# Graph layer: queries beside values, mix in two banks, additions between chunk sums

**Trace summary.** The page is one execution under the profiler, slowest core; times in us unless marked ns, Lnnn a source line. Parts: engine busy times, 40 slices in busy tenths (PEclk is TensorE's granted clock), DMA queues, the critical chain, the costliest instruction groups (busy, mean ns, idle before and its releaser), DMA issues.

```text
span 1332.3 us, 18888 instructions
## 1 busy us (share of the span) xinstructions
PE 1121.9 (84%) x4902; PEld 870.9 (65%) x4903; DVE 761.6 (57%) x1416; ACT 568.2 (43%) x1634; POOL 678.4 (51%) x774
## 2 busy tenths in 40 slices
PE   0888688868878999698777756599999999999996
PEld 0786566647646887587655446467777777777774
DVE  7796879887886888845597785712222222222221
ACT  1846687668865888633243212011111211211121
POOL 0006777677777777777774610623333333333332
PEclk9997899988998999899899975799999999999998
DMA  6202334533355333354735358011122121112221
GB/s 159 78 24 83 104 107 94 102 107 107 96 96 115 107 106 104 103 110 130 279 105 197 87 117 297 9 24 32 31 32 35 33 34 31 31 31 31 33 34 20
DMA packets 46797, 115.12 MB, mean 86 GB/s; under 512 B 11588, under 2 KB 20152, under 8 KB 46603
## 3 DMA queue, kind: packets, MB, share of 16 engines
q0 software_dynamic: 35328, 81.83, 27.1%
q1 hardware_dynamic: 10690, 30.73, 6.9%
q10 hardware_dynamic: 710, 1.75, 0.6%
HBM read 97.20 MB, written 17.07 MB: 86 GB/s over the span
## 4 chain that ended last, share of the span: by engine, by line
PE 62%; DVE 20%; issue 8%; ACT 4%; DMA 2%; POOL 2%; DVEq 1%; POOLq 0%; ACTq 0%
PE ps L1111 20%; PE ps L1126 11%; PE ps L924 10%; PE ps L889 7%; DVE state L1520 5%; PE ps L930 3%; PE ps L1119 3%; DVE arena L1329 2%; PE ps L1073 1%; PE ps L873 1%; DVE arena L1193 1%; PE ps L987 1%; DMA state<-support_table,work 1%; ACT state L689 1%; DVE arena L1327 1%
## 5 line engine op out<-in xcount | busy, mean ns | idle before, releaser
L568 POOL DMA_INDIRECT state<-support_table,work x512 | 488.9, 955 | 278.3 <-issue 106.9
L924 PE MATMUL ps<-state 128*125 128x256 f32 x1024 | 308.2, 408 | 83.4 <-DVE state L1520 40.2
L924 PEld LDWEIGHTS ps<-state 128*125 128x125 f32 x1024 | 188.5, 197 | 161.4 <-issue 80.7
L1520 DVE TENSOR_TENSOR state<-state,ps 125x256 f32 x512 | 213.8, 418 | 125.7 <-PE ps L924 80.8
L1111 PE MATMUL ps<-arena,work 128*128 x896 | 269.4, 453 | 0.8 <-ACT work L630 0.7
L889 PE MATMUL ps<-arena 125*128 125x272 f32 (+3 forms) x850 | 232.1, 397 | 7.5 <-ACT arena L673 4.0
L1111 PEld LDWEIGHTS ps<-arena,work 128*128 128x128 f32 x896 | 166.7, 191 | 79.2 <-issue 3.7
L1619 DVE TENSOR_TENSOR work<-ps,work 128x682 f32<-128x682 f32 x56 | 48.6, 869 | 284.0 <-ACT work L808 284.0
L689 ACT ACTIVATE state<-state,work 128x125 f32<-128x125 f32 x512 | 163.6, 386 | 111.1 <-DVE state L1376 111.0
L670 ACT ACTIVATE arena<-arena 125x136 f32<-125x136 f32 (+3 forms) x425 | 159.5, 391 | 104.4 <-DVE arena L1329 104.1
L889 PEld LDWEIGHTS ps<-arena 125*128 125x128 f32 x850 | 165.4, 198 | 36.3 <-issue 10.2
(11 more groups left out here) (210 smaller groups left out, 986.0 us busy)
## 6 DMA issues: line engine op xcount, KB each, us to landing
arena<-in_w_up SPq DMA_DIRECT2D x32, 341.0 KB, 7.1
state<-support_table,work POOLq DMA_INDIRECT x512, 2.8
arena<-in_w_down SPq DMA_DIRECT2D x16, 384.0 KB, 9.1
support_table<-state SPq DMA_DIRECT2D x5, 560.0 KB
x_out<-state SPq DMA_DIRECT2D x1, 2800.0 KB
norm_table<-state SPq DMA_DIRECT2D x5, 560.0 KB
state<-in_x SPq DMA_DIRECT2D x3, 560.0 KB
state<-in_x ACTq DMA_DIRECT2D x2, 560.0 KB
```

The costliest lines, as they stand in the source:

```text
L568: pool.indirect_dma_start(out=gbuf[:, n % RG, :], out_offset=None, in_=support_table, in_offset=bass.IndirectOffsetOnAxis(ap=gidx[:, n:n + ...
L924: pe.matmul(slot_ps(n), onehot[:, n % RG, :], gbuf[:, n % RG, :], start=True, stop=True)\
L1520: v.tensor_tensor(a, a, slot_ps(n), ALU.add).then_inc(chunk_added, 1)
```

**Old kernel.**

| | before |
|---|---|
| median of 3 | 1335.02 us (1334.04 to 1336.4) |
| the profiled execution: time, span | 1334.08 us, 1332.3 us |
| granted clock, mean | 0.937 |
| TensorE (PE) busy | 1121.9 us (84%) |
| VectorE (DVE) busy | 761.6 us (57%) |
| ScalarE (ACT) busy | 568.2 us (43%) |
| GpSimd (POOL) busy | 678.4 us (51%) |
| the chunk loop, first to last addition | 110.1 to 778.1 us |

**Task.**

```python
xn = layernorm(x)
support = xn @ W
gnn = segment_sum(support[src] * edge_weight[:, None], dst, 3125)
q, k, v = heads(xn @ Wqkv)                 # 8 heads of 32
q = softmax(q, axis=-1) * 32 ** -0.5       # along each head's 32
k = softmax(k, axis=2)                     # along the 3125 nodes
context = einsum('bhnd,bhne->bhde', k, v)
mix = layernorm_gamma(einsum('bhde,bhnd->bhne', context, q) @ Wout)
x = x + gnn + mix
x = x + experts_top2(layernorm(x))
```

**Change tried.** The 13 query pairs go into turns 44 to 51, two, one, one, two, one, two, one and three a turn, in bank 6; the values are left with bank 5 alone. Shift, Exp and division of the queries come with them, in turns 46 to 53. The mix takes turns 53 to 59, two pairs a turn, in banks 5 and 6 by turns, and `use_mix` comes three chunks behind its product (k = 6 for k = 3, and k = 2 of the next turn for k = 7). Variance, root and reciprocal come in turn 60, and one addition of the mix stands before each of the last 25 chunk additions. Two expert loads, which wait for the last query product, become free to start with it. `variance` and `reciprocal_std` are the two halves of `deviation`.

```diff
-    A_Q = A_MASK
+    Q_PER_TURN = (2, 1, 1, 2, 1, 2, 1, 3)
+    Q_TURN = [A_V + w for w, n in enumerate(Q_PER_TURN) for _ in range(n)]
+    A_MIX = A_MASK + 2
+    A_STD = A_MIX + (PAIRS - 1) // 2 + 1
+    ADDED_AT = range(A_STD * GU + 7, TURNS * GU)
...
+    def q_projected_in(u):
+        return [i for i in range(PAIRS) if Q_TURN[i] == u]
+
     def q_shifted_in(u):
-        return [r for r in range(T // GB) if A_Q + last_pair(r) // 2 + 1 == u]
+        return [r for r in range(T // GB) if Q_TURN[last_pair(r)] + 1 == u]
+
+    def q_place(u, k):
+        places = (1, 3, 7) if len(q_projected_in(u)) == 3 else (3, 7)
+        return next((i for at, i in zip(places, q_projected_in(u)) if at == k), None)
 
     def mixed_in(u):
-        return [i for i in range(PAIRS) if A_Q + last_pair(min(2 * i + 1, T - 1) // GB) // 2 + 3 == u]
+        return [i for i in range(PAIRS) if A_MIX + i // 2 == u]
...
-                    if k and pair_at(u, k, A_Q) is not None:
-                        copy_q(pair_at(u, k, A_Q))
-                    if (n - u * GU) // 2 < len(mixed_in(u)):
-                        copy_qT(mixed_in(u)[(n - u * GU) // 2])
+                    for v, at in ((u - 1, 7), (u, 1), (u, 3)):
+                        if n == (v * GU + at + 3) // 2 * 2 and q_place(v, at) is not None:
+                            copy_q(q_place(v, at))
+                    if n - u * GU in (2, 6) and (n - u * GU) // 4 < len(mixed_in(u)):
+                        copy_qT(mixed_in(u)[(n - u * GU) // 4])
+                    if n == A_STD * GU + 4:
+                        act.wait_ge(var_ready, 2)
+                        act.activation(rstd, rstd, ACT.Sqrt).then_inc(std_ready, 1)
...
             def project_v(i):
-                if i == 1:
-                    pe.wait_ge(k_shifted, T // GB)
-                if i >= 2:
-                    pe.wait_ge(v_ready, i - 1)
-                project(i, 5 + i % 2, slice(D, 2 * D), v_psum)
+                if i == 0:
+                    pe.wait_ge(kmaxb_ready, 1)
+                else:
+                    pe.wait_ge(v_ready, i)
+                project(i, 5, slice(D, 2 * D), v_psum)
 
             def project_q(i):
                 if i == 0:
-                    pe.wait_ge(v_ready, PAIRS)
+                    pe.wait_ge(k_shifted, T // GB)
                 else:
                     pe.wait_ge(q_copied, i)
-                project(i, 5, slice(2 * D, 3 * D), q_psum)
+                project(i, 6, slice(2 * D, 3 * D), q_psum)
...
             def mix(i):
                 pe.wait_ge(mixw_ready, 1)
                 pe.wait_ge(qT_ready, i + 1)
-                if i >= 1:
-                    pe.wait_ge(mix_used, i)
+                if i == 1:
+                    pe.wait_ge(q_copied, PAIRS)
+                if i >= 2:
+                    pe.wait_ge(mix_used, i - 1)
                 for t in tiles_of_pair(i):
                     for c in range(DC):
-                        mm = pe.matmul(ps[0:P, 6, t % 2 * D:(t % 2 + 1) * D],
+                        mm = pe.matmul(ps[0:P, 5 + i % 2, t % 2 * D:(t % 2 + 1) * D],
...
-                    if k in (0, 2, 4) and k // 2 < len(pairs):
-                        transpose_q(pairs[k // 2])
-                    if k in (2, 4, 6) and k // 2 - 1 < len(pairs):
-                        mix(pairs[k // 2 - 1])
+                    if k in (0, 4) and k // 4 < len(pairs):
+                        transpose_q(pairs[k // 4])
+                    if k in (3, 7) and k // 4 < len(pairs):
+                        mix(pairs[k // 4])
...
-            def add_mix(t0, t1):
-                for t in range(t0, t1):
-                    steps.mark(v.scalar_tensor_tensor(acc_tile(t), Q[:, t * D:(t + 1) * D], rstd[:, t:t + 1], acc_tile(t),
-                                                      ALU.mult, ALU.add))
-                steps.wait()
+            def add_mix(t):
+                steps.link(v.scalar_tensor_tensor(acc_tile(t), Q[:, t * D:(t + 1) * D], rstd[:, t:t + 1], acc_tile(t),
+                                                  ALU.mult, ALU.add))
...
-                    if k in (3, 5, 7) and (k - 3) // 2 < len(pairs):
-                        use_mix(pairs[(k - 3) // 2])
+                    if k == 6 and pairs:
+                        use_mix(pairs[0])
+                    if k == 2 and len(mixed_in(u - 1)) == 2:
+                        use_mix(mixed_in(u - 1)[1])
+                    if n == A_STD * GU + 3:
+                        steps.wait()
+                        variance(2)
+                    if n == A_STD * GU + 6:
+                        reciprocal_std(2)
+                    for t in mix_added_at(n):
+                        add_mix(t)
...
             dve.wait_ge(chunk_added, NCH)
-            steps.wait()
-            deviation(2)
-            add_mix(0, T)
             dve.sem_inc(x1_ready, 1)
```

More of the change, by code:

```diff
@@ L104, in k_maxed_in, with mix_added_at @@
         return [r for r in range(T // GB) if A_K + last_pair(r) + 1 == u]
+    def q_projected_in(u):
+        return [i for i in range(PAIRS) if Q_TURN[i] == u]
     def q_shifted_in(u):
-        return [r for r in range(T // GB) if A_Q + last_pair(r) // 2 + 1 == u]
+        return [r for r in range(T // GB) if Q_TURN[last_pair(r)] + 1 == u]
+    def q_place(u, k):
+        places = (1, 3, 7) if len(q_projected_in(u)) == 3 else (3, 7)
+        return next((i for at, i in zip(places, q_projected_in(u)) if at == k), None)
     def mixed_in(u):
-        return [i for i in range(PAIRS) if A_Q + last_pair(min(2 * i + 1, T - 1) // GB) // 2 + 3 == u]
+        return [i for i in range(PAIRS) if A_MIX + i // 2 == u]
+    def mix_added_at(n):
+        return range(*even(T, len(ADDED_AT))[n - ADDED_AT[0]]) if n in ADDED_AT else ()
     def pair_at(u, k, first):
@@ L116, in gps_layer_program @@
     assert all(len(RANK_AT[g]) == 5 for g in range(2, NG)) and RANK_AT[3][-1] < A_K
-    assert max(len(mixed_in(u)) for u in range(TURNS)) <= 3 and sum(len(mixed_in(u)) for u in range(TURNS)) == PAIRS
+    assert len(Q_TURN) == PAIRS and max(Q_TURN) <= A_MASK and A_STD < TURNS
+    assert all(Q_TURN[last_pair(min(2 * i + 1, T - 1) // GB)] + 2 <= A_MIX + i // 2 for i in range(PAIRS))
     ctx = ExitStack()
@@ L729, in copy_v @@
                 copy(V4[:, 2 * i:2 * i + n, :, 0:L],
-                     ps[0:P, 5 + i % 2, 0:n * D].rearrange("p (t c n) -> p t c n", t=n, c=DC)).then_inc(v_ready, 1)
+                     ps[0:P, 5, 0:n * D].rearrange("p (t c n) -> p t c n", t=n, c=DC)).then_inc(v_ready, 1)
             def copy_q(i):
@@ L734, in copy_q @@
                 act.wait_ge(q_psum, i + 1)
-                copy(Q[:, 2 * i * D:(2 * i + n) * D], ps[0:P, 5, 0:n * D]).then_inc(q_copied, 1)
+                copy(Q[:, 2 * i * D:(2 * i + n) * D], ps[0:P, 6, 0:n * D]).then_inc(q_copied, 1)
             def exp_q(r):
@@ L779, in _ @@
                         exp_k(r)
-            act.wait_ge(var_ready, 2)
-            act.activation(rstd, rstd, ACT.Sqrt).then_inc(std_ready, 1)
             def router_copy(g, k, tiles):
@@ L1024, in _ @@
                         context(pair_at(u, k + 1, A_V + 1))
-                    if pair_at(u, k, A_Q) is not None:
-                        project_q(pair_at(u, k, A_Q))
+                    if q_place(u, k) is not None:
+                        project_q(q_place(u, k))
                     if u == A_MASK and k == 4:
@@ L1034, in _ @@
                         for c in range(DC):
-                            mm = pe.matmul(ps[:, 6, c * D:(c + 1) * D], ctxT[:, c, :], wout_sb[:, c, :],
+                            mm = pe.matmul(ps[:, 5, c * D:(c + 1) * D], ctxT[:, c, :], wout_sb[:, c, :],
                                            start=True, stop=True)
                         mm.then_inc(mixw_psum, 1)
-                    if k in (0, 2, 4) and k // 2 < len(pairs):
-                        transpose_q(pairs[k // 2])
-                    if k in (2, 4, 6) and k // 2 - 1 < len(pairs):
-                        mix(pairs[k // 2 - 1])
[L1044 to L1052, removed]
+                    if k in (0, 4) and k // 4 < len(pairs):
+                        transpose_q(pairs[k // 4])
+                    if k in (3, 7) and k // 4 < len(pairs):
+                        mix(pairs[k // 4])
             def tiles_of(g):
@@ L1283, in tile_stats, with variance @@
                 return stats6[:, bass.ds(t * 6, 6)]
-            def deviation(turn, t0=0, t1=T):
-                at = slice(t0, t1)
+            def variance(turn):
+                at = slice(0, T)
                 steps.mark(v.tensor_tensor(mean[:, at], stats[:, at, 1], stats[:, at, 4], ALU.add))
@@ L1296, in deviation, with reciprocal_std @@
                  .then_inc(var_ready, 1)
-                if turn == 1:
-                    rank_base(0)
+            def reciprocal_std(turn):
                 dve.wait_ge(std_ready, turn)
-                steps.link(v.reciprocal(rstd[:, at], rstd[:, at]))
+                steps.link(v.reciprocal(rstd, rstd))
```

(21 more changed lines are left out.)

**Forecast.** The prediction took GpSimd's gathers, 1.25 us a chunk, to set the pace until turn 51. From 1335.0 us it took 10.7 us for the additions and 9 us for lost gathers: about 1315.5 us, within 1306 to 1326.

**Effect.** The kernel needs nearly the same time, 0.31% less.

| | before | after |
|---|---|---|
| median | 1333.5 us (6 runs) | 1329.3 us (6 runs, 1328.7 to 1331.1) |
| ratio of the times, 95% interval | | 0.9969 (0.9957 to 0.9981) |
| the profiled execution: time, span | 1334.08, 1332.3 us | 1329.08, 1327.3 us |
| last chunk addition ends | 778.1 us | 784.5 us |
| statistics of x1 begin | 790.2 us | 785.0 us |

The kernel is 4.2 us faster, not 18 to 20. The tail behind the loop is gone (12.2 us became 0.5), but the loop ends 6.4 us later. What follows the statistics is as long as before: 542.1 us before, 542.3 us after, to the end of the span.

A forecast was written before the change was run, and what follows sets the result against it.

The forecast's parts named there:

- 10.7 us for the additions behind the loop: After the last chunk: nearly all of the 11.7 us of variance and 25 mix additions goes, less about 1 us.
- 9 us of lost gathers: From 680 to 760 us: 51 gathers instead of 64, 13 missing being 16 us, of which 8 to 10 us come back.
- The gathers set the pace at 1.25 us a chunk up to turn 51: Loop until turn 51: GpSimd's gathers set the pace, 32 in 40 us, 10 us a turn of eight chunks.
- Both engines fall behind by 10 to 15 us, and the ring takes up most of that: Where query work moves in: TensorE and VectorE lag an estimated 10 to 15 us, mostly absorbed by 16 gathered chunks.
- A half turn of TensorE takes 4.35 us, and the query pairs raise a turn to 10.4 to 12.2 us: Eight turns on TensorE: 13 query pairs of 1.73 us raise a turn from 8.7 us to 10.4 to 12.2 us.
- The lighter turns 53 to 60 win back part: Turns 53 to 60, being lighter, win back part of the estimated 10 to 15 us that TensorE and VectorE fall behind.
- In turns 61 to 63 the additions are level with the gathers, and 10.7 us is won: Turns 61 to 63: VectorE has about 1.2 us a chunk, level with the gathers; the additions' move wins 10.7 us.
- TensorE's clock might hold over the end of the loop: Router's products after the idle stretch: clock at 0.53; if it held, up to 9 us more, little of it counted.
- The strongest way to slower: Turns 44 to 52: mutual waits fill the ring, gathers stop, 27 us lost against 20 won, about 1342 us; slower 0.07.

**Why the prediction was wrong.**

The prediction was 1315.5 us with a range of 1306 to 1326, from two gains: 10.7 us for the additions behind the loop, and 9 us of lost gathers. Measured were 1329.3 us against 1333.5 before. The direction was right, the size was not: placing the additions gave 3 to 4 us, and the last gather started no earlier than before (769.3 us against 769.7).

**The main cause.** The change builds up a backlog of gathered chunks and then cannot work it off. The turns that took in the query work beside the values are 14.4 us longer in turns 44 to 50 (78.7 against 64.3 us), where TensorE is idle for 0.9 us of 69, and 5.6 us longer in turns 51 and 52 (32.1 against 26.5), where TensorE waits 12.4 us for VectorE. The ring of 16 is full by turn 50, and from then on GpSimd stops for each buffer that is not yet free. It starts its last gather at 752.3 us when the query products and the shifts and divisions are nearly all left out, but at 769.3 us in the changed kernel. Turns 53 to 59, now without the query products and with the mix in two banks, are 18.5 us shorter (75.1 against 93.5; which of the two does it was not tried), so the sum of all this is about nothing: with the additions put back behind the loop the kernel took 1333.2 us, the time of the kernel before.

Parts of the cause were taken away one by one. Without the query products the kernel took 1315.6 us, without most of the queries' shift and division 1317.6 us, without both 1310.7 us. The two gains, 13.7 and 11.7 us, don't add up to the 18.6 us of both together: with both parts left out turns 51 and 52 took 26.1 us, and with the shifts and divisions alone left out, with the ring full, 20.3. Why these turns are longer there, with the ring almost empty (4 chunks at turn 51), is not shown. With one 0.55 us copy of ScalarE moved ahead, and all the work left in, the kernel took 1316.6 us: turns 53 to 59 are then 12.4 us shorter, and the ring goes down from 16 to 10 chunks. That this lies next to the predicted time is chance, since the lag and the gain from the additions are still not those of the prediction.

Point by point:

- *The gathers set the pace at 1.25 us a chunk up to turn 51.* As the pace of GpSimd this holds in both kernels (32 gathers in 40 us). But in turns 44 to 50 of the kernel before the loop was faster than that, 64.3 us against the gathers' 70: it was working off a backlog, from 8 or 9 of the 16 buffers in turn 44 to 4 at turn 51. The work moved there took this away first and then filled the ring.
- *Both engines fall behind by 10 to 15 us, and the ring takes up most of that.* This is the first step that failed. The lag was 20 us against the kernel before, and 21 us against the pace of the gathers (110.8 us for nine turns of 10 us). With 7 or 8 buffers free at 1.25 us each the ring could take up 9 or 10 us. It took up the 9 us of turns 44 to 50, and the 12 us of turns 51 and 52 fell on a full ring and stopped the gathers: 23 in place of 32 from 640 to 680 us. With the shifts and divisions cut to a fortieth there were 32 again.
- *A half turn of TensorE takes 4.35 us, and the query pairs raise a turn to 10.4 to 12.2 us.* Right: 10.4 to 12.4 us were measured for turns 44 to 49, and the half turn with a query pair took 6.07 us.
- *The lighter turns 53 to 60 win back part.* The second step that failed. Turns 53 to 58 took 10.5 to 12.2 us, longer than the gathers' 10, so the ring stayed full; 8.8 us are enough for the same work once the copy is moved. In turns 54 to 59 the mix product at the fourth chunk of the turn waited for ScalarE's copy of the transposed queries, six times, 13.8 us in all. The trace has the copy (0.55 us) start 3.1 us after its input was ready, with ScalarE idle for 2 us of these, because in ScalarE's program it stands behind four weighings of one-hot rows for the next turn, and these behind VectorE's comparison that makes the rows. The Trainium skill, page "PSUM — Partial Sum Buffer", section "Engine vs sequencer instructions", says: "ScalarE/VectorE/GpSimdE queues are strict FIFO". The trace agrees. The prediction checked each engine's load in these turns, not the order of ScalarE's program.
- *In turns 61 to 63 the additions are level with the gathers, and 10.7 us is won.* The third step that failed. With about 13 gathered chunks waiting, the gathers don't set the pace there. A chunk addition and a mix addition take VectorE 1.08 us together. The way from turn 60 to the end took 36.0 us in the changed kernel and in all four of its variants that leave the additions there, and 29.2 us with the additions behind the loop. What hides is only the time for which VectorE would have waited for the last chunks, 7.9 us in that variant. Placing the additions was worth 3.9 us by the medians, 2.9 us by the ratios; put alone into the kernel before, where the ring is full at turn 61, it cost 2.1 us (1335.2 against 1333.1).
- *TensorE's clock might hold over the end of the loop.* It did not, as the prediction mostly assumed: 0.58 from 780 to 800 us, against 0.53, and the stage from the statistics to the router's result took 30.3 us in both.
- *The strongest way to slower: TensorE and VectorE wait for each other in turns 44 to 52, the ring fills and the gathers stop.* The ring did fill and the gathers did stop, at 20 us for nine turns in place of the 27 us named. The waiting was not mutual for most of it: TensorE was full in turns 44 to 50, and only in turns 51 and 52 did it wait for VectorE. The prediction gave slower a chance of 0.07, although its own sum for turns 44 to 52 nearly led to a full ring.

In one sum, with VectorE's one comparison per turn as the mark of the turn in both traces, from the kernel before to the one after: -1.1 us ahead of turn 44, +14.4 in turns 44 to 50, +5.6 in turns 51 and 52, -18.5 in turns 53 to 59, +6.0 from turn 60 to the last chunk, -11.7 behind it, together -5.3 us in the profiled pair.

Left open: whether the delay of VectorE in turns 51 and 52 would fall with another place for one of the query groups; that was not tried. Nor were the early loads of two experts tried alone. Where they run, from 640 to 680 us, a gather takes 5.7 us (median) from issue to landing against 2.9 in the kernel before. They don't hold the changed kernel there: with the shifts and divisions cut and the loads left in, a gather took 6.1 us and turns 51 and 52 still fell to 20.3, and in the changed kernel no wait of TensorE from 641 to 684 us ended on a transfer.

**What to carry to other kernels.**

Before work is moved into a stretch that "keeps pace", count how much of the buffer between producer and consumer is already in use there, and whether the consumer is just working it off. The slack is the free buffers times the producer's period, here 7 or 8 times 1.25 us, and a stage that then runs slower than the producer never gives it back. Then follow each new wait through the program of the engine that ends it, since a 0.55 us copy behind another engine's result held six turns, and moving it was worth 12.7 us. Work put between the last steps of a loop is hidden only by that engine's idle time there; with a backlog there is none, so remove the backlog first.

**What the runs showed of the hardware.**

A VectorE operation that waits for the one before it started later here than one that doesn't. The 25 mix additions behind the loop, with no wait between them, took 9.98 us: 0.40 us from start to start, though one is busy for 0.48, so each starts before the last one ends. Between chunk additions, each waited for, a mix addition starts 0.45 us after the start of a chunk addition of 0.42 us, and the next chunk addition 0.63 us after that, 1.08 us for the pair. Chunk additions in a row, each waited for too, come every 0.56 us (seven in 3.79 us in the kernel before, the last of them 0.42):

```profile
762.57 3.79 DVE L1520 TENSOR_TENSOR state<-state,ps 125x256 f32 x7
```

So a mix addition between them takes 0.52 us in place of 0.40, about 3 us more for the 25. How much of that is the wait alone isn't shown, since the neighbours differ too. The Trainium skill, page "VectorE: DVE Perf Modes", section "The DRAIN you can't avoid", gives eight copies the same time with a semaphore after each as with one after the last. The additions here differ from that: the waited form, between chunk additions, is about 30% longer, and for them the measurement decides.
